# A decoder layer in one kernel: two expert steps placed between the second pair's attention operations

## The chip, the cores and the metric

The kernel runs on one core of one Trainium2 chip. The time is device microseconds of one execution; lower is better.

## The reference

Input `x` is 2 x 1024 tokens of 256 numbers. Three residual blocks follow one another, each fed by a layer norm of its input. The third is a mixture of experts with 64 experts, six per token, at most 128 tokens per expert:

```python
x = x + ssd_block(_layernorm(x))            # state-space scan, chunks of 64, 8 heads of 64
x = x + xattn(_layernorm(x), ctx)           # softmax(x ctx^T) ctx, 77 context rows
x = x + ffn(_layernorm(x))
# ffn
scores = softmax(xf @ gate_w.T)
_, idx = top_k(scores + gate_b, 6)
order = argsort(idx.reshape(-1)); pos = rank of a token within its expert
xb = zeros((64, 128, 256)).at[se, pos].set(xf[tok], mode='drop')
h = silu(xb @ w1.T) * (xb @ w3.T)           # per expert, inner width 176
yb = h @ w2.T
y = zeros_like(xf).at[tok].add(yb[...] * weight)
z = (silu(xf @ ws1.T) * (xf @ ws3.T)) @ ws2.T   # shared expert, inner width 352
return y + z
```

All arithmetic of the reference is in float32.

## The kernel before

The 2048 tokens are taken in four groups of 512, each of four tiles of 128 tokens. Each engine has its own instruction list, written out by hand in order, and engines wait for one another by counting semaphores. `rounds` (L416) fixes the order: `front(0)`, then `scan(g)` and `tail_and_front(g, g + 1)` for the groups 0 to 2, then `finale(3)` for the last group (`LAST` is 3).

For every token tile GpSimd scatters the token's row (its 256 normed numbers, its 64 scores and its own number) to the DRAM table `expert_rows`, one indirect DMA for each of the six choices (L716). The slots come from `ranks` (TensorE, L1918 and L1919) and `place` (VectorE, L1428 to L1440).

After that the experts are worked off in steps. A step of an expert loads its up and down weights (`load_expert`, L598 and L599, two DMAs of 496 and 48 KB) and its 128 rows (`load_rows`, L595, 160.5 KB), turns the rows (`rows_in`, TensorE, L1963), copies them (`rows_out`, ScalarE, L1043), multiplies up (`up`, TensorE, L1975, 12 matmuls with their weight loads), applies the gate (`gates`, L1051 and L1052; `product`, L1533 and L1534), multiplies down (`down`, L1986 and L1987), weighs (`weigh`, L1545) and adds the result to DRAM by an indirect DMA (`add_early` or `add_rows`, GpSimd).

Six experts that are already full after the first two groups are the early steps 0 to 5. They stand within `finale`, between the operations of the last group; steps from 6 on are in a long loop behind it. That loop needs the complete table, so SyncE waits at L639 for the last scatter before it loads the rows of steps 6 and 7.

In `finale` the four tiles are taken as two pairs, `early` (0, 1) and `late` (2, 3). A pair goes through attention score, softmax (`softmax`, ScalarE, L979), turned probabilities (`turn_probs`, L1863), attention (`attend`, L1870), its output sum on VectorE (`attention_out`, L1361), the norm for the router (`router_rows`, VectorE, L1118), its turn (`turn_xf`, by the helper `blocks`, L1635), `logits` (L1883), `choose` and `ranks`. On VectorE the order around the change is: `choose(early)`, `attention_sums(late)`, `place(early)`, `attention_out(late)`, `keep_weight` of steps 0 to 2 (L1526), `router_rows(late)`. On GpSimd, `finale` ends the scatters of group 2, then sends one scatter of group 3, takes the square root for the second pair's router norm, and sends the rest of group 3's scatters with four scatter-adds between and behind them.

PSUM has eight banks: `A`, `B`, `C` and `DD`, two each. The up matmuls of a step go to `B[step.odd()]`; the turned rows and the result of an early step go to `A`.

SyncE waits in `scan(LAST)` for the output sum of group 2 and stores it. It then waits for the list of full experts, reads six numbers from it (`entry`), waits for the last scan matmul, and issues the twelve weight loads. After three more waits it issues the six row loads:

```python
sp.wait_ge(s_full.sem, s_full.of(0))
full = [entry(q) for q in range(FIRST)]
sp.wait_ge(m_y.sem, m_y.of(LAST))
for q in range(FIRST):
    load_expert(q, full[q])
sp.wait_ge(t_yg.sem, t_yg.of(LAST))
sp.wait_ge(s_sumsq.sem, s_sumsq.of(LAST))
for b in range(2):
    sp.wait_ge(sent[b].sem, sent[b].of(0))
for q in range(FIRST):
    load_rows(q, full[q])
```

Of the kernel before, what the change touches and what calls it, by code (L numbers as in the profile page):

```python
# [104 lines left out]
def decoder_layer(nc, x, cst, picks, lnwb, w_in, conv_w, conv_b, rows8, skip_w, norm_w, w_out, ctx_in, ctx_t,  # L105
# [14 lines left out]
    with ExitStack() as ctx:  # L120
# [305 lines left out]
            return (DD if g == LAST and t < 2 else B)[t % 2]  # L426

        def turned_xf(g, t):
            return (DD if g == LAST else B)[t % 2]

        def shared_banks(g, n):

            return DD if g == LAST else (A[n % 2], B[n % 2])

        def pair_end(t):
            return t // 2 * 2 + 2
# [64 lines left out]
        def _(sp):  # L501
# [44 lines left out]
            def scan(g):  # L546

                if g:
                    sp.wait_ge(m_sc.sem, m_sc.of(g - 1))
                if g:  # L550
                    sp.wait_ge(m_att.sem, m_att.of(g - 1))
                sp.dma_start(ctx_s[:], ctx_in[g]).then_inc(ctx_loaded.sem, 16)
                sp.dma_start(ctx_t_s[:], ctx_t[g]).then_inc(ctx_loaded.sem, 16)
                if g:
                    store_out(g - 1)
                if g == 0:
                    for t in range(TILES):
                        sp.wait_ge(m_rows.sem, m_rows.of(g, 2 * t + 2))
                        fill_rows(8 * t, 8 * t + 4)
                        sp.wait_ge(m_y.sem, m_y.of(g, t + 1))  # L560
                        fill_rows(8 * t + 4, 8 * t + 8)
# [38 lines left out]


            sp.wait_ge(s_full.sem, s_full.of(0))
            full = [entry(q) for q in range(FIRST)]
            sp.wait_ge(m_y.sem, m_y.of(LAST))
            for q in range(FIRST):
                load_expert(q, full[q])
            sp.wait_ge(t_yg.sem, t_yg.of(LAST))
            sp.wait_ge(s_sumsq.sem, s_sumsq.of(LAST))
            for b in range(2):
                sp.wait_ge(sent[b].sem, sent[b].of(0))  # L610
            for q in range(FIRST):
                load_rows(q, full[q])

            sp.wait_ge(s_elist.sem, s_elist.of(0))
            n_active = number_of(sp, slice(LIST, LIST + 1), FIRST + EXPERTS, FIRST)
# [248 lines left out]
        def _(act):  # L864
# [181 lines left out]
            def gates(step):  # L1046
                act.wait_ge(m_h.sem, step.of(m_h))
                if step.needs(4):
                    act.wait_ge(s_hx.sem, step.of(s_hx, 4))
                b, up = step.buf(), B[step.odd()]  # L1050
                act.activation(h1[:, b, 0, :], up[:, 0:P], ACT.Silu).then_inc(s_h1.sem, 1)  # L1051
                act.activation(h1[0:TAIL, b, 1, :], up[0:TAIL, 2 * P:3 * P], ACT.Silu).then_inc(s_h1.sem, 1)  # L1052

# [6 lines left out]
            def finale(g):  # L1060
                early, late = PAIRS
                step = [Step(None, j) for j in range(FIRST)]
                scan(g)
                out_side(g, None, early)
                rows_to_score(g, early)
                out_side(g, None, late)
                softmax(g, early)
                probs_over(g, early)
                rows_to_score(g, late)
                route_in(g, early)  # L1070
                route_exp(g, early)
                softmax(g, late)
                probs_over(g, late)
                rows_out(step[0], 0)
                rows_out(step[1], 0)
                route_in(g, late)
                route_exp(g, late)
                gates(step[0])
                gates(step[1])
                shared_act(g, 0)  # L1080
                rows_out(step[2], 0)
                gates(step[2])
                shared_act(g, 1)
                rows_out(step[3], 0)
                gates(step[3])
                shared_act(g, 2)
                rows_out(step[4], 0)
                gates(step[4])
                rows_out(step[5], 0)
                gates(step[5])  # L1090
# [8 lines left out]
        def _(dve):  # L1099
# [428 lines left out]
            def product(step):  # L1528
                dve.wait_ge(s_h1.sem, step.of(s_h1))
                if step.needs(4):  # L1530
                    dve.wait_ge(m_yo.sem, step.of(m_yo, 4))
                b, up = step.buf(), B[step.odd()]
                dve.tensor_tensor(hx[:, b, 0, :], h1[:, b, 0, :], up[:, P:2 * P], ALU.mult).then_inc(s_hx.sem, 1)  # L1533
                dve.tensor_tensor(hx[0:TAIL, b, 1, :], h1[0:TAIL, b, 1, :], up[P // 2:P // 2 + TAIL, 2 * P:3 * P],  # L1534
                                  ALU.mult).then_inc(s_hx.sem, 1)
# [94 lines left out]
        def _(pe):  # L1630
# [333 lines left out]
                ins.then_inc(t_xb.sem, 1)  # L1964

            def up(step):
                q, b = step.slot(), step.odd()
                pe.wait_ge(w_in_e[q].sem, step.round(w_in_e[q]))
                pe.wait_ge(s_xbt.sem, step.of(s_xbt))
                if step.needs(2):  # L1970
                    pe.wait_ge(s_hx.sem, step.of(s_hx, 2))
                for n in range(3):
                    for k in range(KD):
                        w = up_weights(q, k, n)
                        ins = pe.matmul(B[b][0:w.shape[1], n * P:(n + 1) * P], w, xb_t[:, step.buf(), k, :],  # L1975
                                        start=(k == 0), stop=(k == KD - 1))
                ins.then_inc(m_h.sem, 1)

# [44 lines left out]
            def finale(g):  # L2023
# [38 lines left out]
                attention_score(g, 2)  # L2062
                logits(g, early)
                attention_score(g, 3)
                turn_probs(g, late)
                attend(g, late)
                ranks(g, early)
                pe.wait_ge(s_x2.sem, s_x2.of(g, 2))
                rows_in(step[0], 0)
                up(step[0])  # L2070
                rows_in(step[1], 0)
                up(step[1])
                turn_xf(g, late)
# [90 lines left out]
```

## Time and profile before

| | us |
|---|---|
| median of 3 runs | 479.22 |
| the three runs | 475.82, 479.22, 479.44 |
| the profiled execution's own time | 475.85 |
| its span, first to last instruction | 474.0 |
| mean granted TensorE clock, share of full | 0.911 |

Every number of the trace is from the one profiled execution, in us from the start of its span. The engines are PE (TensorE matmul), PEld (TensorE weight load), DVE (VectorE), ACT (ScalarE), POOL (GpSimd) and SP (SyncE); SPq stands for DMAs and other instructions in SyncE's own list. L with a number is a line of the kernel. The names of buffers that share memory are mixed up in the rows: expert weights show as `m_s`, `raw` or `conv`, expert rows as `y_off` or `xdec`, the turned rows as `xdec`, the step's inner values as `xdt`, its result as `zs`.

### The profile page before, as it was taken

Reading aid. Unit: us, or ns where it says so; the run is one execution under the profiler, and the core shown is the slowest. Engines: PE = TensorE matmul, PEld = TensorE weight load, DVE = VectorE, ACT = ScalarE, POOL = GpSimd, SP = SyncE. Lnnn points to the kernel's source line nnn. Section 1 sums busy time; section 2 is a strip of 40 time slices with the busy share of each in tenths; the row PEclk is TensorE's granted clock in tenths of the full one; section 3 lists DMA queues with packets and bytes.
Section 4 is the critical chain, followed back from the end, with each engine's and each line's share of the span. In section 5 each row is a group of like instructions: output and inputs, shape, how many; then the busy total and the mean of one; then the engine's idle time right before and its main releaser. Section 6 shows DMA issues by size and latency. Waiting matters only on the chain.

```text
span 474.0 us, 8112 instructions
## 1 busy us (share of the span) xinstructions
PE 406.6 (86%) x2164; PEld 284.1 (60%) x2164; DVE 274.6 (58%) x934; ACT 214.2 (45%) x579; POOL 226.3 (48%) x238
## 2 busy tenths in 40 slices
PE   0988999899899989989998988999689989999800
PEld 0346777654686755458775545788575567777600
DVE  3686646679953577896448578764636233444400
ACT  1557835574943556586264565823213103323200
POOL 3221651130344566735355375976657764553630
PEclk9996899999799989988999899799659999999955
DMA  8502370590101125010010001001920669998235
GB/s 255 175 1 70 132 268 2 186 306 12 28 1 44 57 77 179 3 25 1 1 47 2 1 5 28 0 3 47 294 76 4 161 169 284 261 279 253 71 65 114
DMA packets 37077, 47.25 MB, mean 100 GB/s; under 512 B 10183, under 2 KB 31988, under 8 KB 36560
## 3 DMA queue, kind: packets, MB, share of 16 engines
q1 hardware_dynamic: 28416, 42.38, 28.4%
q0 software_dynamic: 8624, 4.43, 5.5%
q8 instruction: 16, 0.26, 0.2%
q14 instruction: 21, 0.17, 0.1%
HBM read 29.07 MB, written 36.16 MB: 138 GB/s over the span
## 4 chain that ended last, share of the span: by engine, by line
PE 60%; DVE 13%; ACT 7%; issue 5%; DMA 4%; POOL 3%; SPq 3%; POOLq 0%; DVEq 0%; ACTq 0%
PE bank L1975 8%; PE bank L1782 6%; PE bank L1662 5%; PE bank L1933 4%; PE bank L1775 4%; PE bank L1675 4%; PE bank L1987 3%; PE bank L1817 3%; PE bank L1986 2%; PE bank L1635 2%; PE bank L1763 2%; PE bank L1963 2%; PE bank L1741 2%; ACT m_s L946 2%; DMA y_off<-expert_rows 2%
## 5 line engine op out<-in xcount | busy, mean ns | idle before, releaser
L716 POOL DMA_INDIRECT expert_rows<-xf,slot_i x96 | 100.6, 1048 | 34.5 <-issue 26.7
L1158 DVE SCALAR_TENSOR_TENSOR conv<-raw,conv_w_s,conv 128x512 f32<-128x512 f32 x60 | 44.7, 750 | 14.2 <-ACT conv L895 12.8
L727 POOL TENSOR_TENSOR xdec<-xdt,e_end 128x512 f32<-128x512 f32 x15 | 21.7, 1445 | 53.4 <-issue 34.2
L1675 PE MATMUL bank<-xnt,w_in_s 128*128 128x512 f32 x80 | 40.6, 648 | 1.0 <-ACT xnt L876 1.0
L946 ACT ACTIVATE m_s<-bank,cum 128x128 f32<-128x128 f32 x128 | 35.0, 398 | 8.2 <-PE bank L1741 8.0
L734 POOL TENSOR_TENSOR y_off<-y_off,zs 128x512 f32<-128x512 f32 x12 | 18.9, 1573 | 35.0 <-DVE y_off L1302 35.0
L1782 PEld LDWEIGHTS bank<-xdt,m_s 128*128 128x128 f32 x256 | 31.3, 197 | 0.3
L1782 PE MATMUL bank<-xdt,m_s 128*128 128x64 f32 x256 | 31.5, 277 | 0.0
L1817 PE MATMUL bank<-w_out_s,yg_t 128*128 128x256 f32 x128 | 29.8, 380 | 0.0
L1662 PE MATMUL bank<-w_in_s,xnt 128*128 128x512 f32 x64 | 28.5, 595 | 1.2 <-ACT zs L883 1.2
L1043 ACT ACTIVATE xdec<-bank 128x256 f32<-128x256 f32 x28 | 10.8, 385 | 41.4 <-PE bank L1963 41.3
L1975 PE MATMUL bank<-xdec,m_s 128*128 128x128 f32 (+1 forms) x180 | 25.4, 295 | 2.2 <-ACT xdec L1043 1.1
L1675 PEld LDWEIGHTS bank<-xnt,w_in_s 128*128 128x128 f32 x80 | 16.3, 213 | 16.8 <-issue 15.0
L894 ACT ACTIVATE raw<-bank 128x512 f32<-128x512 f32 x20 | 12.0, 598 | 31.2 <-PE bank L1675 29.6
L1975 PEld LDWEIGHTS bank<-xdec,m_s 128*128 128x128 f32 (+1 forms) x180 | 23.4, 205 | 3.3 <-issue 3.3
L1817 PEld LDWEIGHTS bank<-w_out_s,yg_t 128*128 128x128 f32 x128 | 23.4, 190 | 2.7
L836 POOL DMA_INDIRECT second_sum<-zs,tab_s x10 | 15.4, 1540 | 17.6 <-DVE zs L1545 9.0
L1775 PEld LDWEIGHTS bank<-skip_diag,conv 128*128 128x128 f32 x128 | 18.7, 225 | 7.2 <-issue 7.2
L1898 PE MATMUL bank<-xf_t,ws_s 128*128 128x512 f32 (+1 forms) x48 | 23.0, 602 | 0.0
L1277 DVE TENSOR_TENSOR m_s<-m_s,gm 128x1024 f32<-128x1024 f32 x16 | 22.8, 1425 | 0.0
L1904 PE MATMUL bank<-xf_t,ws_s 128*128 128x512 f32 (+1 forms) x48 | 22.6, 592 | 0.0
L1933 PE MATMUL bank<-ws_s,hs 128*128 128x256 f32 (+1 forms) x96 | 22.4, 382 | 0.0
(218 smaller groups left out, 903.9 us busy)
## 6 DMA issues: line engine op xcount, KB each, us to landing
m_s<-w_main SPq DMA_DIRECT2D x16, 496.0 KB, 4.0
expert_rows<-blank SPq DMA_DIRECT2D x8, 642.0 KB, 4.8
y_off<-expert_rows SPq DMA_DIRECT2D x22, 160.5 KB, 4.1
expert_rows<-blank SPq DMA_DIRECT2D x4, 802.5 KB, 9.4
raw<-w_main SPq DMA_DIRECT2D x6, 496.0 KB, 4.1
conv<-w_main SPq DMA_DIRECT2D x6, 496.0 KB, 3.4
x_s<-x SPq DMA_DIRECT2D x4, 512.0 KB, 4.6
out<-o_s SPq DMA_DIRECT2D x4, 512.0 KB, 2.9
```

The lines of the kernel that those rows point to most:

```text
L716: pool.indirect_dma_start(out=rows_dram, out_offset=bass.IndirectOffsetOnAxis(ap=slot_i[:, b, t, k:k + 1], axis=0), in_=xf[:, b, t, :], in ...
L946: ins = act.activation(m_s[:, t, h, :], DD[half][:, j * P:(j + 1) * P], ACT.Relu, scale=-1.0, bias=cum[:, t, h:h + 1])
L1158: dve.scalar_tensor_tensor(out=conv[:, c, :], in0=raw[:, c, j:j + GROUP], scalar=conv_w_s[:, c, j:j + 1], in1=conv[:, c, :], op0=ALU.mult, ...
L1277: dve.tensor_tensor(m_s[:, t], m_s[:, t], gm[:, t, :].unsqueeze(1).to_broadcast([P, HEADS, P]), ALU.mult).then_inc(s_m.sem, 1)
L1662: ins = pe.matmul(DD[t % 2][:], xnt[:, k, t * P:(t + 1) * P], w_in_s[:, k, 0:INNER], start=(k == 0), stop=(k == KD - 1))
L1675: ins = pe.matmul(DD[c % 2][:], w_in_s[:, k, INNER + c * P:INNER + (c + 1) * P], xnt[:, k, :], start=(k == 0), stop=(k == KD - 1))
L1775: pe.matmul(B[t % 2][:, c * P:(c + 1) * P], conv[:, c, t * P:(t + 1) * P], skip_diag[:, c, :], start=(c == 0), stop=False)
L1782: ins = pe.matmul(B[t % 2][:, h * HEAD:(h + 1) * HEAD], m_s[:, t, h, :], xdt[:, t, h * HEAD:(h + 1) * HEAD], start=False, stop=(h == HEADS ...
L1817: ins = pe.matmul(half_bank(A, t), yg_t[:, t % 2, k, :], w_out_s[:, k, :], start=(k == 0), stop=(k == INNER // P - 1))
L1898: ins = pe.matmul(into[0][0:hi - lo, :], ws1_s[:, k, lo:hi], xf_t[:, k, :], start=(k == 0), stop=(k == KD - 1))
L1933: ins = pe.matmul(half_bank(C, t % 2), hs[0:hi - lo, n, t * P:(t + 1) * P], ws2_s[0:hi - lo, n, :], start=(n == 0), stop=(n == len(SB) - 1))
L1975: ins = pe.matmul(B[b][0:w.shape[1], n * P:(n + 1) * P], w, xb_t[:, step.buf(), k, :], start=(k == 0), stop=(k == KD - 1))
```

## The change

Within `finale`, TensorE takes `rows_in(step[0])` and `up(step[0])` ahead of `turn_probs(late)`, so that the first of the early steps stands between the fourth attention score and the second pair's probabilities, and the second after `ranks(early)`. Before, both stood after `ranks(early)`. ScalarE's copy `rows_out(step[0])` moves ahead of the second pair's softmax. The up matmuls of all early steps go to the banks `DD`; the second pair's turned router rows and the shared expert's matmuls of the last group go to `B`. SyncE no longer stores group 2's output in `scan(LAST)`: it reads two numbers, loads the weights and then the rows of steps 0 and 1, stores, and then for each of the steps 2 to 5 reads the number, loads weights and rows.

```diff
         def turned_xf(g, t):
-            return (DD if g == LAST else B)[t % 2]
+            return (DD if g == LAST and t < 2 else B)[t % 2]
 
         def shared_banks(g, n):
 
-            return DD if g == LAST else (A[n % 2], B[n % 2])
+            return B if g == LAST else (A[n % 2], B[n % 2])
+
+        def raised(step):
+
+            return (DD if step.early() else B)[step.odd()]
...
-                if g:
+                if g and g < LAST:
                     store_out(g - 1)
...
             sp.wait_ge(s_full.sem, s_full.of(0))
-            full = [entry(q) for q in range(FIRST)]
+            full = [entry(q) for q in range(2)]
             sp.wait_ge(m_y.sem, m_y.of(LAST))
-            for q in range(FIRST):
+            for q in range(2):
                 load_expert(q, full[q])
             sp.wait_ge(t_yg.sem, t_yg.of(LAST))
             sp.wait_ge(s_sumsq.sem, s_sumsq.of(LAST))
             for b in range(2):
                 sp.wait_ge(sent[b].sem, sent[b].of(0))
-            for q in range(FIRST):
+            for q in range(2):
                 load_rows(q, full[q])
+            store_out(LAST - 1)
+            for q in range(2, FIRST):
+                e = entry(q)
+                load_expert(q, e)
+                load_rows(q, e)
...
-                b, up = step.buf(), B[step.odd()]
+                b, up = step.buf(), raised(step)
...
                 route_exp(g, early)
+                rows_out(step[0], 0)
                 softmax(g, late)
                 probs_over(g, late)
-                rows_out(step[0], 0)
                 rows_out(step[1], 0)
...
-                        ins = pe.matmul(B[b][0:w.shape[1], n * P:(n + 1) * P], w, xb_t[:, step.buf(), k, :],
+                        ins = pe.matmul(raised(step)[0:w.shape[1], n * P:(n + 1) * P], w, xb_t[:, step.buf(), k, :],
...
                 attention_score(g, 3)
+                pe.wait_ge(s_x2.sem, s_x2.of(g, 2))
+                rows_in(step[0], 0)
+                up(step[0])
                 turn_probs(g, late)
                 attend(g, late)
                 ranks(g, early)
-                pe.wait_ge(s_x2.sem, s_x2.of(g, 2))
-                rows_in(step[0], 0)
-                up(step[0])
                 rows_in(step[1], 0)
                 up(step[1])
```

## Rows read from the trace of the kernel before

**Rows 1.** The page: the span, and the chain that ended last by engine.

```profile
span 474.0 us, 8112 instructions
...
PE 60%; DVE 13%; ACT 7%; issue 5%; DMA 4%; POOL 3%; SPq 3%; POOLq 0%; DVEq 0%; ACTq 0%
```

**Rows 2.** The chain that ended last, 326 to 346: start, duration, what.

```profile
326.41 0.39 SPq L544
...
331.46 0.36 SPq L598
...
338.00 7.79 DMA y_off<-expert_rows
```

**Rows 3.** TensorE's timeline, 335 to 354: start, duration; idle before it in brackets.

```profile
335.42 1.12 PE L1635 MATMUL bank<-cs,xl 128*128 128x128 f32 x4 [3.03 <-DVE xl L1118]
336.83 1.11 PE L1635 MATMUL bank<-cs,xf 128*128 128x128 f32 x4 [0.29 <-DVE xf L1118]
...
340.19 1.08 PE L1847 MATMUL bank<-ctx_t_s,xl_t 128*128 128x77 f32 x4
342.19 0.80 PE L1863 MATMUL bank<-cs,probs 128*77 128x128 f32 x2 [0.92 <-ACT probs L979]
...
344.92 0.26 PE L1918 MATMUL bank<-chosen,lt_b 128*128 128x64 bf16 x1
...
345.93 0.66 PE L1963 MATMUL bank<-cs,y_off 128*128 128x128 f32 x2 [0.59 <-DMA y_off<-expert_rows]
347.15 2.90 PE L1975 MATMUL bank<-xdec,m_s 128*128 128x128 f32 x12 [0.57 <-ACT xdec L1043]
...
353.74 1.06 PE L1635 MATMUL bank<-cs,xf 128*128 128x128 f32 x4
```

**Rows 4.** Stretches of 1 us: busy time of each engine, granted clock, DMA share, GB/s.

```profile
260.00:261.00 1.00, 0.48 (x3) 0.35 (x3) 0.42 (x5) 0.71 (x5) 0.70 (x2) 0.54 0.03 1
...
263.00:264.00 1.00, 1.00 (x3) 0.40 (x2) 0.00 (x0) 0.00 (x0) 0.00 (x0) 0.75 0.00 0
...
335.00:336.00 1.00, 0.58 (x3) 0.55 (x4) 0.79 (x4) 0.00 (x0) 0.76 (x2) 0.59 0.90 307
...
355.00:356.00 1.00, 1.00 (x7) 1.00 (x8) 0.00 (x0) 0.22 (x1) 0.95 (x1) 0.67 0.03 1
```

**Rows 5.** VectorE's timeline, 324 to 351.

```profile
324.14 0.14 DVE L1469 TENSOR_SCALAR e_list_i<-bank 1x6 int32<-1x6 f32 x1
...
345.38 0.23 DVE L1428 SCALAR_TENSOR_TENSOR fits<-bank,chosen 128x64 f32<-128x64 f32 x1 [1.01 <-PE bank L1919]
...
350.88 0.73 DVE L1118 TENSOR_SCALAR xf<-x,mv,rstd 128x256 f32<-128x256 f32 x2
```

**Rows 6.** GpSimd's timeline, 341 to 384.

```profile
341.63 0.97 POOL L716 DMA_INDIRECT expert_rows<-xf,slot_i  x1 [0.30 <-issue]
347.40 0.97 POOL L716 DMA_INDIRECT expert_rows<-xf,slot_i  x1 [4.80 <-DVE slot_i L1440]
...
383.83 0.97 POOL L716 DMA_INDIRECT expert_rows<-xf,slot_i  x1 [0.31 <-issue]
```

**Rows 7.** SyncE's waits, 290 to 400: total, times, longest.

```profile
SPq L639 <- DMA expert_rows<-xf,slot_i: 5.7, 1, 5.7
```

**Rows 8.** SyncE's timeline, 384 to 402.

```profile
386.20 0.88 SPq L595 DMA_DIRECT2D xdec<-expert_rows  x2
```

**Rows 9.** DMA issues of 384 to 388: count, KB each, median us to landing.

```profile
xdec<-expert_rows SPq DMA_DIRECT2D x2, 160.5 KB, 3.1
```

**Rows 10.** The chain that ended last, 390 to 392.

```profile
390.77 0.78 PE bank L1963 x4
391.54 0.16 issue
391.70 1.57 PE bank L1975 x12
```

**Rows 11.** ScalarE's timeline: the last sum of squares, and the first pair's last exponential.

```profile
328.60 0.20 ACT L963 ACTIVATION_READ_ACCUMULATOR square<-y_off 128x1 f32 x1
...
341.32 0.20 ACT L1007 ACTIVATION_READ_ACCUMULATOR xf<-bank,neg_max 128x1 f32 x1
```

More of the change, by code:

```diff
@@ L1531, in product @@
                     dve.wait_ge(m_yo.sem, step.of(m_yo, 4))
-                b, up = step.buf(), B[step.odd()]
+                b, up = step.buf(), raised(step)
                 dve.tensor_tensor(hx[:, b, 0, :], h1[:, b, 0, :], up[:, P:2 * P], ALU.mult).then_inc(s_hx.sem, 1)
@@ L1966, in up @@
             def up(step):
-                q, b = step.slot(), step.odd()
+                q = step.slot()
                 pe.wait_ge(w_in_e[q].sem, step.round(w_in_e[q]))
```

## The prediction

> **What bounds the kernel now.** I began with the page's shares of the chain that ended last: TensorE has 60% of it, every other engine 13% or less, so what counts is when TensorE gets on [rows 1]. The change touches only the last group, so next I read the chain from 326 us on. The reader is to see that it leaves TensorE there: SyncE issues the store of the group before at 326.41, only then reads six expert numbers, issues the first weight load at 331.46 and the first load of expert rows at 338.00, which lands after 7.79 us, at 345.79 [rows 2]. TensorE's own timeline shows what that cost: the turn of step 0's rows stands at 345.93 with 0.59 us idle before it, each of the steps 0 and 1 then takes 1.22 us from the start of its turn to the start of its up matmuls (the turn, 0.66, and the wait for ScalarE's copy, 0.57) and 2.90 us of up matmuls, and the turn of the second pair's rows for the router comes at 353.74 [rows 3]. Two other idle places are seen there: 3.03 us before 335.42 (VectorE's normed rows are awaited) and 0.92 us before 342.19 (ScalarE's softmax).
>
> Third, the granted clock. It is 0.59 in the slice from 335 to 336, so the clock fell at about 335.2, behind those 3.03 us of idleness, and it is 0.67 in the slice from 355 to 356, so it came back at about 355.7 [rows 4]. All matmuls between the two are at 1.2 GHz of the 2.4 GHz.
>
> Last, the queues beside TensorE, to see what is nearly as late as it is. VectorE places the first pair's ranks at 345.38, then does the second pair's attention output and three weight columns, and normalizes the second pair's router rows at 350.88, 2.9 us ahead of TensorE's need at 353.74 [rows 3, 5]. GpSimd ends its scatters of the third group at 342.6, waits 4.80 us for the first pair's slots, starts at 347.40, and from there on sends one piece after the other: the last of them, 36 us later, at 383.83, still with only 0.31 us of issue before it [rows 6]. SyncE waits 5.7 us for that last scatter [rows 7] and issues the rows of steps 6 and 7 at 386.20 [rows 8], two loads in 0.88 us, landing 3.1 us after issue [rows 9], thus at 389.3 and 389.8. TensorE turns them at 390.77 and about 391.2, and the first matmul of the long loop is at 391.70 [rows 10]. So GpSimd's chain is 1.4 us from the critical path, and its head hangs on the ranks of the first pair, which TensorE computes.
>
> **The change, part by part.** (1) SyncE. The list of full experts is written at 324.14 [rows 5]. Six numbers took from 326.80 to 331.46, 0.78 us each; twelve weight loads took 331.46 to 338.00, 0.54 us each [rows 2]. New: two numbers, to about 325.9; four weight loads, to 328.1; then the wait for the last sum of squares, 328.80 [rows 11]; so rows 0 and 1 are issued at about 328.9 and 329.5, 9.1 us earlier than now. Ahead of them are 1.1 MB of weights and not 3.3 MB. Their landing is bounded by 3.1 us after issue (rows with an empty queue) and 7.79 us (with all six experts ahead), 332 to 337.3 [rows 2, 9]; I take 333, nearer to the first. Even the late end is 4 us before TensorE wants them. The store is issued at about 330.1 and not 326.41; its readers are the first scatter-add on GpSimd and the output sum on VectorE, both over 30 us later: nothing. Experts 2 to 5 now go number, weights, weights, row, some 2.4 us each: the last row is issued at about 339.6, where now it is 341. Nothing.
>
> The Trainium skill, "DMA: Bandwidth & Descriptors", section "Anatomy of one DMA — SWDGE (gpsimd) path", has a fit of 2.0 us plus the bytes at 436 GB/s for one transfer; for a load of 160.5 KB that would be an estimate of 2.4 us, where the row above has 3.1 us. With either, the rows are there long before they are needed.
>
> (2) TensorE. After the fourth score (340.19, 1.08 us, end 341.27) step 0 follows, and not the second pair's probabilities. Its wait on the first pair's attention output is long met. Its turn and its up matmuls take 1.22 + 2.90 = 4.12 us at the low clock [rows 3], so the probabilities are turned at 345.4 and not 342.19: later by 3.2 us. What this covers: the idle 0.92 us before 342.19, and the 0.59 us before 345.93 are gone. What it costs: everything that hangs on the probabilities and the ranks is 3.2 us later, which is parts 4 and 5.
>
> (3) ScalarE. Its copy of step 0's rows stands ahead of the second pair's softmax. ScalarE is free at 341.5 [rows 11], the turn ends at 341.9, the copy takes 0.39 us or so, and the softmax is done near 343.1, under the up matmuls that run to 345.4. Hidden; without that cover it would be 0.7 us.
>
> (4) The second pair. Ranks of the first pair: 344.92 + 3.2 = 348.1. VectorE places them at 348.6, and its unbroken row of work from there to 350.88 shifts too, so the second pair's rows are ready to turn at about 354.1 plus half of 0.73, 354.5. TensorE meanwhile has step 1 to do: ranks done 348.5, plus 4.12 gives 352.6, then it idles 1.9 us. The turn comes at 354.5 and not 353.74, later by 0.7 us [rows 3, 5]. The wait for the rows from memory is removed, and VectorE's chain takes its place. If the clock comes back at the same 355.7, this +0.7 is all on TensorE's path up to the long loop, whose steps 0 to 5 have the same work in both orders. The other banks cost nothing: the second pair's turn, the shared matmuls and the up matmuls merely exchange two pairs of banks, and each first use lies behind a read that is already waited for.
>
> (5) GpSimd and the rows of steps 6 and 7. The head of its queue moves from 347.40 to 350.6. In 36 us of back-to-back scatters there is no idle place to absorb it [rows 6]. The last scatter is then at 387.0, SyncE is released at 389.4 in place of 386.2, the rows land at 392.5 and 393.0. TensorE took them at 390.77 and about 391.2, which had 1.4 us to spare [rows 8 to 10]. So 3.2 - 1.4 = **+1.8 us** at the start of the long loop. In that loop TensorE is the bound up to the end, so nothing gives this back. TensorE's own +0.7 lies inside it. Since the two waits run side by side, the sum is the larger, not both.
>
> Sum: 475.85 + 1.8 = 477.6 us against the profiled execution (span 474.0 and 1.85 us around it). The three runs have 475.82, 479.22 and 479.44: the profiled one is like the fastest and the median is 3.4 us above it. With the same step on the median I forecast **481.0 us**.
>
> **Rivals.** A, the clock comes back before step 0's up matmuls. Now the clock stays low over a stretch with pauses of 0.3 to 0.9 us, and comes back after TensorE worked without a pause from 351.05 on. In the new order it works without one from 336.83 to 341.9. If the clock is back by 342, up takes 1.57 us as for step 6 [rows 10], the probabilities and attention take half, and the ranks come only 0.3 us later than now. The turn at 353.74 could come 2 us earlier, but the rows of steps 6 and 7 land 0.3 later than now: the gain is capped at 1.4 - 0.3 = 1.1 us, 478.1 us (474.7 for the profiled one). Against it: the 0.5 us pause for ScalarE's copy comes at once, and the idleness before 335.42 is unchanged.
>
> The Trainium skill, "TensorE: Matmul & The Clock Gate", section "What's actually happening", says that the throttled state is the default and that activity releases it. By that rule moving step 0 into an idle place would bring the clock back sooner, which is this rival. The trace agrees in direction, not in place: the clock came back behind the longest unbroken work [rows 4].
>
> B, GpSimd's chain is hidden. The slower executions have 3.4 us more, whose place no row shows. If TensorE reaches the long loop that much later in them, GpSimd has 4.8 us to spare, and only part 4 counts: +0.7, or nothing when the clock comes back between 345.4 and 352 and shortens step 1 and what follows: 479.2 to 479.9 us.
>
> C, clearly slower: the clock falls or stays low once more. TensorE now idles 1.9 us before 354.5, and 1.8 us where it awaits the rows of step 6. A low stretch of the trace, 260.1 to 263.5 [rows 4], costs half of its 3.4 us, 1.7 us. With one such stretch in either place: 1.8 + 1.7 = +3.5, 482.7 us; in both +5.2, 484.4 us. It decides from the point where the clock after 355.7, or between 388 and 396, is below full. For it: the clock fell behind 3.03 us of idleness at 335.2. Against: the idle times here are shorter.
>
> D, it doesn't do what it says: step 0's rows land after 341.3, as other waits hold SyncE. Then the probabilities wait too. With the landing of now, 345.8, all of part 2 shifts by another 4.6 us: 485.6 us. The 4 to 8 us of margin of part 1 speak against it.
>
> **Chances.** Forecast (+1 to +2.5) 0.43; A 0.22; B 0.15; C 0.16; D 0.04. A measurement of this kernel can tell about 1% (4.8 us) from no change. Forecast, B and nearly all of A lie within it; A with a median that falls on the short kind of execution is faster, 0.07; C with two low stretches, C or the forecast with a median on a still longer kind, and D are slower, 0.16; same 0.77. The range takes in A with half of the 3.4 us between executions, 478.1 - 1.7 = 476.4, and C with both stretches, 484.4. The forecast's own range is 480.2 to 481.7.
>
> **What would show it.** Row loads issued near 329; the turn of step 0 near 341.2 with no DMA wait; ranks of the first pair near 348; an idle place of some 2 us before the second pair's router turn, ended by VectorE; GpSimd's first scatter of this group near 350.6; SyncE released by it near 389.4; the first turn of the long loop ended by a DMA, near 392.5. The prediction is wrong if the clock is full in the slice from 342 to 345, if that last wait is not there, or if the turn of the second pair is earlier than 353.7.

## The result, and the profile after

| | before | changed kernel |
|---|---|---|
| median of 13 executions each, us | 479.44 | 479.21 |
| lowest and highest, us | 470.93, 492.26 | 475.74, 490.41 |
| ratio of the changed kernel to before, 95% interval | | 1.0085 (1.005 to 1.0121) |
| ratio in a second comparison (e2) | | 1.0006 (0.9968 to 1.0043) |
| ratio of the kernel before to itself (e1) | 1.0023 (0.9966 to 1.0081) | |

The first ratio alone says slower by 0.85%. It leaves out disturbed executions, that is, those more than 1.5% above the fastest of the same kernel, and one execution of before at 470.93 set that bound low. All executions of this study together, 111 of before and 26 of the changed kernel, have medians of 478.04 and 478.03 us and means of 479.40 and 479.38 us. So in time the two kernels can't be told apart: no change within 1%.

The profiled execution of the changed kernel took 490.41 us. The page shows the span and the chain's shares by engine:

```profile
span 488.6 us, 8112 instructions
...
PE 61%; DVE 15%; ACT 6%; issue 5%; POOL 3%; DMA 3%; SPq 1%; POOLq 0%; DVEq 0%; ACTq 0%
```

The span is 14.6 us longer than that of [rows 1], but the change has no part in most of it: the turn of the second pair's rows for the score, which both kernels reach with the same work on TensorE, stands at 347.76 and not at 335.42. Of these 12.3 us, 11.6 are there already at GpSimd's 25th scatter (251.37 for 239.79), long before the first instruction that the change moves. Up to the turn the granted clock is 0.92 in place of 0.94, and TensorE is busy for 309.3 us in place of 300.1. From here on I count from that turn. S is the stretch from it to the first up matmul of the long loop. It is 391.70 - 335.42 = 56.28 us before and 405.37 - 347.76 = 57.61 us after, so **the place of the change is 1.33 us longer**.

TensorE's timeline of the changed kernel over the same work as [rows 3]; start, duration, and in brackets the idle time before it:

```profile
347.76 1.01 PE L1644 MATMUL bank<-cs,xl 128*128 128x128 f32 x4 [3.02 <-DVE xl L1127]
...
353.40 0.63 PE L1972 MATMUL bank<-cs,y_off 128*128 128x128 f32 x2
354.60 2.90 PE L1984 MATMUL bank<-xdec,m_s 128*128 128x128 f32 x12 [0.57 <-ACT xdec L1052]
357.29 0.63 PE L1872 MATMUL bank<-cs,probs 128*77 128x128 f32 x2
358.07 1.22 PE L1879 MATMUL bank<-ctx_s,probs_t 77*128 77x256 f32 x4
359.14 0.20 PE L1927 MATMUL bank<-chosen,lt_b 128*128 128x64 bf16 x1
...
360.24 1.57 PE L1984 MATMUL bank<-xdec,m_s 128*128 128x128 f32 x12 [0.57 <-ACT xdec L1052]
365.42 1.12 PE L1644 MATMUL bank<-cs,xf 128*128 128x128 f32 x4 [3.61 <-DVE xf L1127]
366.58 1.97 PE L1892 MATMUL bank<-gate_s,xf_t 128*128 128x64 f32 x8
368.34 3.73 PE L1907 MATMUL bank<-xf_t,ws_s 128*128 128x512 f32 x4
```

Step 0's turn stands at +5.6 with no wait for rows; the probabilities are at +9.5 where they were at +6.8, and the first pair's ranks at +11.4 where they were at +9.5. Then a new idle place opens: 3.61 us, ended by VectorE's router rows. The turn behind it is at +17.7, slightly earlier than before (+18.3). But the shared expert's four matmuls (L1907) behind it take 3.73 us and not 1.94, which is the low clock. The stretches of 1 us show it, with the columns of [rows 4], the granted clock third from the right:

```profile
348.00:349.00 1.00, 0.77 (x4) 0.29 (x2) 0.49 (x3) 0.57 (x2) 0.82 (x2) 0.53 1.01 316
358.00:359.00 1.00, 0.93 (x4) 0.85 (x5) 0.00 (x0) 0.23 (x2) 0.00 (x0) 0.85 0.00 0
364.00:365.00 1.00, 0.00 (x0) 0.00 (x0) 0.27 (x3) 0.00 (x0) 0.83 (x1) 1.00 0.00 0
365.00:366.00 1.00, 0.58 (x3) 0.56 (x4) 0.68 (x3) 0.00 (x0) 0.87 (x1) 0.56 0.03 1
371.00:372.00 1.00, 1.00 (x3) 0.48 (x2) 0.90 (x8) 0.73 (x4) 0.69 (x2) 0.53 0.03 6
```

Where [rows 4] have one low stretch of 20.5 us, there are two here: from about +0.3 to +10.5, and, from the end of the 3.61 us of idleness on, from +17.4 to +24.2. In this profile the clock came back 10 us earlier, and then it was lost once more.

VectorE's timeline shows who held the router turn; compare [rows 5]:

```profile
359.45 0.23 DVE L1437 SCALAR_TENSOR_TENSOR fits<-bank,chosen 128x64 f32<-128x64 f32 x1 [2.74 <-PE bank L1928]
...
363.36 0.15 DVE L1535 COPY weight<-y_off 128x1 f32 x1 [0.88 <-issue]
...
364.88 0.15 DVE L1535 COPY weight<-y_off 128x1 f32 x1 [0.61 <-issue]
364.95 0.73 DVE L1127 TENSOR_SCALAR xf<-x,mv,rstd 128x256 f32<-128x256 f32 x2
```

It waits 2.74 us for the ranks, where it waited 1.01 us, and is then 5.50 us from the ranks to the router rows, as before (345.38 to 350.88). GpSimd starts at +13.7 and not +12.0, and has no idle place in the run of scatters that follows, here its first and its last, as in [rows 6]:

```profile
361.48 0.97 POOL L725 DMA_INDIRECT expert_rows<-xf,slot_i  x1 [6.54 <-DVE slot_i L1449]
...
397.86 0.97 POOL L725 DMA_INDIRECT expert_rows<-xf,slot_i  x1 [0.30 <-issue]
```

SyncE's timeline answers to [rows 2, 8]. Row loads 0 and 1 are issued at 341.35, 6.4 us ahead of the start of S, the last of the six at 351.59, and the rows of steps 6 and 7 at 400.23:

```profile
341.35 0.85 SPq L599 DMA_DIRECT2D y_off<-expert_rows  x2
342.26 0.43 SPq L548 DMA_DIRECT2D out<-o_s  x1
...
351.59 0.33 SPq L599 DMA_DIRECT2D y_off<-expert_rows  x1
...
400.23 0.88 SPq L599 DMA_DIRECT2D xdec<-expert_rows  x2
```

At the start of the long loop the chain of the changed kernel reads as [rows 10] do, with no DMA in it: those rows did not land last. They were near it. The trace has the two loads landing at 403.01 and 404.30, 2.8 and 3.5 us after their issue, and TensorE turns them at 404.43 and 404.77, so the second had 0.5 us to spare.

```profile
404.43 0.78 PE bank L1972 x4
405.21 0.15 issue
405.37 1.57 PE bank L1984 x12
```

### The profile page after: what moved, and what is told of

It is laid out like the page before. It is cut to its first block, busy times and chain, and to the rows that moved or that the text cites. A ratio compares the mean times of both kernels' runs of the same rounds, so it can differ in the third digit from the quotient of the medians.

```text
span 488.6 us, 8112 instructions
## 1 busy us (share of the span) xinstructions
PE 415.1 (85%) x2164; PEld 288.3 (59%) x2164; DVE 274.6 (56%) x934; ACT 213.9 (44%) x579; POOL 225.2 (46%) x238
## 4 chain that ended last, share of the span: by engine, by line
PE 61%; DVE 15%; ACT 6%; issue 5%; POOL 3%; DMA 3%; SPq 1%; POOLq 0%; DVEq 0%; ACTq 0%
PE bank L1984 7%; PE bank L1791 7%; PE bank L1671 5%; PE bank L1784 4%; PE bank L1942 4%; PE bank L1684 4%; PE bank L1826 4%; PE bank L1996 3%; PE bank L1644 3%; PE bank L1772 2%; PE bank L1907 2%; PE bank L1995 2%; PE bank L1762 2%; PE bank L1892 2%; PE bank L1972 2%
## 5 line engine op out<-in xcount | busy, mean ns | idle before, releaser
L725 POOL DMA_INDIRECT expert_rows<-xf,slot_i x96 | 99.5, 1036 | 36.2 <-issue 25.7
L1684 PE MATMUL bank<-xnt,w_in_s 128*128 128x512 f32 x80 | 44.4, 701 | 1.0 <-ACT xnt L885 1.0
L955 ACT ACTIVATE m_s<-bank,cum 128x128 f32<-128x128 f32 x128 | 35.0, 405 | 17.2 <-PE bank L1750 17.1
L1791 PE MATMUL bank<-xdt,m_s 128*128 128x64 f32 x256 | 34.7, 295 | 0.6 <-DVE m_s L1286 0.6
L1791 PEld LDWEIGHTS bank<-xdt,m_s 128*128 128x128 f32 x256 | 34.4, 213 | 1.1 <-DVE m_s L1286 0.7
L1984 PE MATMUL bank<-xdec,m_s 128*128 128x128 f32 (+1 forms) x180 | 24.1, 285 | 2.2 <-ACT xdec L1052 1.1
L1784 PEld LDWEIGHTS bank<-skip_diag,conv 128*128 128x128 f32 x128 | 20.4, 242 | 8.0 <-issue 8.0
L1907 PE MATMUL bank<-xf_t,ws_s 128*128 128x512 f32 (+1 forms) x48 | 24.8, 642 | 0.0
L1984 PEld LDWEIGHTS bank<-xdec,m_s 128*128 128x128 f32 (+1 forms) x180 | 22.2, 195 | 3.2 <-issue 3.2
L1784 PE MATMUL bank<-skip_diag,conv 128*128 128x128 f32 x128 | 23.9, 345 | 0.0
L1292 DVE TENSOR_TENSOR state<-bank,state 128x256 f32<-128x256 f32 x15 | 6.3, 421 | 29.4 <-PE bank L1772 29.4
```

Source lines behind the costliest of these rows:

```text
L725: pool.indirect_dma_start(out=rows_dram, out_offset=bass.IndirectOffsetOnAxis(ap=slot_i[:, b, t, k:k + 1], axis=0), in_=xf[:, b, t, :], in ...
L955: ins = act.activation(m_s[:, t, h, :], DD[half][:, j * P:(j + 1) * P], ACT.Relu, scale=-1.0, bias=cum[:, t, h:h + 1])
L1684: ins = pe.matmul(DD[c % 2][:], w_in_s[:, k, INNER + c * P:INNER + (c + 1) * P], xnt[:, k, :], start=(k == 0), stop=(k == KD - 1))
L1784: pe.matmul(B[t % 2][:, c * P:(c + 1) * P], conv[:, c, t * P:(t + 1) * P], skip_diag[:, c, :], start=(c == 0), stop=False)
L1791: ins = pe.matmul(B[t % 2][:, h * HEAD:(h + 1) * HEAD], m_s[:, t, h, :], xdt[:, t, h * HEAD:(h + 1) * HEAD], start=False, stop=(h == HEADS ...
L1907: ins = pe.matmul(into[0][0:hi - lo, :], ws1_s[:, k, lo:hi], xf_t[:, k, :], start=(k == 0), stop=(k == KD - 1))
```

## The experiments

All are read by S, as the time of an execution is moved much more by what lies outside: the turn where S starts stands between 333.3 and 348.3 us in the fourteen profiles of this study, with the same TensorE work ahead of it (but for the matmuls added in e8, e10 and e12), and what follows S takes 80.1 to 85.8 us. The columns: the ranks of the first pair, the second pair's router turn, the issue of the rows of step 6 (all from the start of S), the wait of the loop's first turn for a DMA, the time within S at the low clock (from 3 us ahead of S), and S. Each row is one profiled execution. e5 and e9 were executed only once, so they have no ratio.

| run | ranks | router turn | rows 6 issued | DMA wait | low clock | S |
|---|---|---|---|---|---|---|
| before | 9.50 | 18.32 | 50.78 | 0 | 20.5 | 56.28 |
| e1, before again | 9.49 | 17.67 | 52.22 | 0 | 23.9 | 57.32 |
| changed | 11.38 | 17.66 | 52.47 | 0 | 17.1 | 57.61 |
| e2, changed again | 12.08 | 18.50 | 53.38 | 0 | 23.9 | 58.67 |
| e3, loads only | 9.50 | 16.22 | 50.81 | 0.93 | 13.7 | 54.82 |
| e4, order only | 16.53 | 22.96 | 57.84 | 0 | 30.7 | 63.68 |
| e5, changed, weights later | 11.39 | 16.32 | 52.52 | 1.37 | 15.8 | 57.05 |
| e6, loads only, adds later | 9.50 | 17.55 | 47.97 | 0 | 23.9 | 57.27 |
| e7, turn first | 9.50 | 15.91 | 50.78 | 1.45 | 14.6 | 55.34 |
| e8, loads only, filled | 6.70 | 14.98 | 48.15 | 0 | 10.2 | 53.07 |
| e9, changed, adds later | 11.28 | 17.56 | 50.08 | 0 | 17.1 | 57.28 |
| e10, changed, filled twice | 8.00 | 14.28 | 49.13 | 1.24 | 1.9 | 53.46 |
| e11, turn first, adds later | 9.49 | 15.91 | 46.23 | 0 | 13.7 | 53.34 |
| e12, e11 filled | 6.63 | 13.24 | 43.58 | 0 | 3.4 | 50.68 |

Where the loop's first turn waits for a DMA, the second turn waits too, and the first up matmul comes 0.3 to 0.5 us behind that second turn. The 54.57 and 54.88 us that the expectations of e6 and e11 name for e3 and e7 end at the second turn; to the first up matmul it is 54.82 and 55.34 us.

**e1, e2: both kernels once more.** No edit.

> The kernel before, unchanged, once more. The stretch S runs from the start of the second pair's turn for the attention score to the first up matmul of the long loop: 56.28 us in the first profile of before, 57.61 us in that of after. Theory 1 (the change costs 1 to 2 us by GpSimd's later start and VectorE's later rows): S is near 56.3 again, within 1.5 us as the clock falls. Theory 2 (the spread between executions, from the places where the clock falls, is all there is): S of the same kernel moves by 1.5 us or more, and the ratio of this kernel to itself misses 1 by up to 1%.

> The changed kernel, unchanged, once more. Theory 1: S near 57.6, GpSimd's first scatter of the group 1.5 to 3.2 us later than before counted from the start of S, the ratio to before between 1.002 and 1.008. Theory 2: S anywhere in 55 to 59, the ratio between 0.99 and 1.01 with no fixed side.

S of one kernel moves by about 1 us, with the time at the low clock. That is less than the 1.5 us that the second theory wanted, but near it, and the ratios (e1 1.0023, e2 1.0006) have no side. At equal time at the low clock, 23.9 us in e1 and e2, the changed kernel's S is 58.67 - 57.32 = 1.35 us longer, and the first two profiles differ by as much. Both theories hold in part: in these four profiles the change costs over 1 us at its place, about as much as S of one kernel moves, and the kernel's time can't show it. In e1 the turn of step 0 came without a wait for rows, so the 0.59 us wait of [rows 3] is itself no fixed cost.

**e3: loads only.** SyncE's new order and the new banks stay; on the other two engines

```diff
-                rows_in(step[0], 0)
-                up(step[0])
                 turn_probs(g, late)
                 attend(g, late)
                 ranks(g, early)
+                rows_in(step[0], 0)
+                up(step[0])
                 rows_in(step[1], 0)
...
-                rows_out(step[0], 0)
                 softmax(g, late)
                 probs_over(g, late)
+                rows_out(step[0], 0)
```

> Only SyncE's new order and the other banks; TensorE and ScalarE keep the order of before, with both steps behind the first pair's ranks. Theory 1: the 0.59 us wait for the rows is gone and nothing else shifts, so S is 0.6 us shorter than before, 55.7, GpSimd starts as before, the ratio is 0.997 to 1.000. Rival (the earlier loads themselves do the harm, by disturbing the transfers of that time): S longer than before, 56.8 or more.

S is 54.82, shorter than expected, as the clock came back earlier (+14.1 for +20.2). The loads do no harm to S. The chain at the loop shows something else, which [rows 10] did not: once TensorE is early, the rows behind GpSimd's last scatter land last.

```profile
395.41 0.98 POOL expert_rows L725
396.40 0.31 issue
396.70 2.08 DMA expert_rows<-xf,slot_i
...
399.06 2.45 DMA xdec<-expert_rows
401.51 0.04 issue
401.55 0.44 PE bank L1972 x2
```

The reader sees scatter, its landing 2.08 us later, SyncE's load, its landing 2.45 us later, and TensorE. The ratio was 1.003 (0.9983 to 1.0078), which doesn't show the shorter S.

**e4: order only.** The new order on TensorE and ScalarE; SyncE stores and loads as before.

```diff
-                if g and g < LAST:
+                if g:
                     store_out(g - 1)
...
-            full = [entry(q) for q in range(2)]
+            full = [entry(q) for q in range(FIRST)]
```

> Only the new order on TensorE and ScalarE, with the other banks; SyncE stores first and loads all weights ahead of all rows, as before. Theory 1: step 0's turn now waits for the rows, which land 10.4 us after the start of S, 4.6 us later than TensorE is ready; the second pair and GpSimd shift by 7 to 8 us, S is 61 to 64, the ratio 1.010 to 1.016. Rival (the probabilities have slack and the long loop is not bound by GpSimd): S under 59.

Step 0's turn waited as expected:

```profile
351.88 0.66 PE L1967 MATMUL bank<-cs,y_off 128*128 128x128 f32 x2 [4.12 <-DMA y_off<-expert_rows]
```

Ranks at +16.5, S 63.68, ratio 1.012 (1.0048 to 1.0192). The new order can't be had without the new loads.

**e5: weights later.** In the changed kernel, on VectorE:

```diff
-                for s in step[0:3]:
-                    keep_weight(s, list_entry(s))
                 router_rows(g, late, 2)
+                for s in step[0:3]:
+                    keep_weight(s, list_entry(s))
```

> The changed kernel with the three weight columns of steps 0 to 2 behind the second pair's router rows on VectorE. Theory 1 (VectorE's unbroken row behind the ranks sets the second pair's router turn): that turn comes 2.3 us earlier counted from the start of S than in the changed kernel (17.7 and 18.5), at 15.4 to 16.2, with TensorE's idle place ahead of it down from 3.6 to about 1.3 us; S falls by less than that, to 56 to 57.5, as the rows of step 6 then land last and the first turn of the long loop is ended by a DMA. Rival (TensorE's order alone sets it): the turn stays at 17.7 or later.

The router turn came 1.3 us earlier than in the first profile and not 2.3 us, since VectorE now waits 1.12 us for the root from GpSimd, which the weight columns had covered. S fell by 0.6 us, and SyncE's rows, issued as in the changed kernel, are now last. So VectorE's row behind the ranks does set the router turn, but at once two other bounds stand close behind it. TensorE's waits of the last group, total, times, longest:

```profile
PE bank L1644 <- DVE xf L1127: 2.7, 2, 2.3
...
PE bank L1972 <- DMA xdec<-expert_rows: 1.4, 1, 1.4
```

**e6, e9: adds later**, in e3's kernel and in the changed kernel. On GpSimd all six early scatter-adds go behind the last scatter:

```diff
-                scatter(g, range(1, TOP * 2 + 1))
-                add_early(step[0])
-                scatter(g, range(TOP * 2 + 1, TOP * 2 + 5))
-                add_early(step[1])
-                scatter(g, range(TOP * 2 + 5, TOP * 3 + 3))
-                add_early(step[2])
-                scatter(g, range(TOP * 3 + 3, TOP * TILES))
-                for s in step[3:]:
+                scatter(g, range(1, TOP * TILES))
+                for s in step:
                     add_early(s)
```

> The kernel of only the new loads (S 54.57, the first turn of the long loop waiting 0.93 us for rows behind GpSimd's last scatter), and GpSimd's early scatter-adds moved behind all scatters. Theory 1 (GpSimd's queue is what the long loop starts on): four adds of 1.9 us leave the queue ahead of the last scatter, SyncE issues the rows of step 6 some 7 us earlier, that wait is gone and S is 53.4 to 53.8 at the same course of the clock. Rival (the rows are late for another reason): S stays at 54.6.

> The changed kernel with GpSimd's early scatter-adds moved behind all scatters. The prediction's step (GpSimd's queue, started later, holds the rows of step 6 and with them the long loop): S falls by 1 us or more against 57.6 to 58.7 at a like course of the clock. The theory after the first profiles (TensorE's own path through the second pair's later rows and the low clock is the later of the two by 0.5 to 1 us): SyncE issues the rows of step 6 some 5 us earlier, yet S stays at 57.6 to 58.7.

e6 misses its number, because in its profile the clock was low for 23.9 us and TensorE, not the rows, was late; so it does not decide e3's case. At equal low time it equals the kernel before (57.27 and 57.32 us). e9 is clear: rows issued 2.4 us earlier than in the first profile of the changed kernel (not 5), at the same 17.1 us of low clock, and S 57.28 against 57.61, with the same plain start of the loop. So GpSimd's queue does not hold the changed kernel, on the one profile that there is. TensorE's rows at the loop:

```profile
389.67 0.78 PE L1966 MATMUL bank<-cs,xdec 128*128 128x128 f32 x4 [0.24 <-issue]
390.60 1.57 PE L1978 MATMUL bank<-xdec,conv 128*128 128x128 f32 x12 [0.15 <-issue]
```

**e7, e11: turn first.** The changed kernel with only the turn ahead of the probabilities; e11 adds the edit of e6.

```diff
                 rows_in(step[0], 0)
-                up(step[0])
                 turn_probs(g, late)
                 attend(g, late)
                 ranks(g, early)
+                up(step[0])
                 rows_in(step[1], 0)
...
-                rows_out(step[0], 0)
                 softmax(g, late)
+                rows_out(step[0], 0)
                 probs_over(g, late)
```

> The changed kernel, but only step 0's turn and copy stand ahead of the second pair's probabilities, its up matmuls behind the first pair's ranks. Theory 1: the turn (0.7 us) fits in the idle 0.92 us, ranks and GpSimd's start stay at 9.5 and 12.0 as before, the 0.57 us wait for the copy goes, the router turn comes 1.2 to 1.8 us earlier than before, at 16 to 17, and S is 54.3 to 55. Rival (any work at that place costs the second pair): ranks at 10.2 or later, S over 56.

> The kernel with only the turn of step 0 ahead (S 54.88, of which 1.45 us wait for rows at the long loop), and the scatter-adds behind all scatters. If GpSimd's queue is what caps this order: the wait is gone, S 53.3 to 53.7 at the same course of the clock, ratio to before 0.992 to 0.998. Rival (as with only the loads, the clock decides and the adds are not seen): S 55 or more.

TensorE's timeline of e7: the turn fits in the idle place, which shrinks from 0.92 to 0.50 us, the ranks stay, and the up matmuls follow them without a wait.

```profile
340.98 0.63 PE L1972 MATMUL bank<-cs,y_off 128*128 128x128 f32 x2
342.11 0.80 PE L1872 MATMUL bank<-cs,probs 128*77 128x128 f32 x2 [0.50 <-ACT probs L988]
...
345.02 0.24 PE L1928 MATMUL bank<-counts,ones_b 128*128 128x64 bf16 x1
345.07 2.91 PE L1984 MATMUL bank<-xdec,m_s 128*128 128x128 f32 x12
```

S is 55.34 with 1.45 us of waiting for rows, and 53.34 in e11, where that wait is gone; up to that wait both had 13.7 us of low clock. Here GpSimd's queue is the bound, and moving the adds gives 2.0 us, the wait and the 0.5 us behind it. The ratios: e7 1.0014 (0.9971 to 1.0058), e11 **0.9937 (0.9891 to 0.9983)**, the only kernel that beats before by S and by its interval at once, apart from e8. It is one of ten ratios, and e12, which has a still shorter S, does not repeat it.

**e8, e10, e12: filled.** Matmuls whose results nothing reads stand in the idle place ahead of S (e8 on e3's kernel, e12 on e11's), in e10 (changed kernel) also ahead of the router turn.

```diff
                 attend(g, early)
+                for _ in range(3):
+                    pe.matmul(DD[0][:], ident, w_in_s[:, 0, 0:INNER], start=True, stop=True)
                 turn_xl(g, 2)
...
                 up(step[1])
+                for _ in range(3):
+                    pe.matmul(B[0][:], ident, w_in_s[:, 0, 0:INNER], start=True, stop=True)
                 turn_xf(g, late)
```

> The kernel of only the new loads, and three matmuls of 128x512 into a free bank (results unused) in TensorE's 3.03 us of idleness ahead of S, some 2.6 us of work at full clock. Theory of the clock (the idleness is what makes the clock fall at S): the clock stays full through S, whose matmuls then take half, and S is 51 to 53.5, held by GpSimd's rows in part. Rival (the clock falls for another reason, as the small matmuls): low again from S on, S 54.5 or more.

> The changed kernel with three matmuls of 128x512 (results unused) in each of TensorE's two idle places, ahead of S and ahead of the second pair's router turn. If the change's cost is in part the clock, lost a second time in the idle place that it makes: the clock is low for less than 12 us between the start of S and the router turn plus 10, not 17 to 24, and S is 54 to 56. Rival (the cost is the order alone): S 57 or more although the clock is fuller.

> The last kernel plus the three idle-time matmuls ahead of S: the candidate that should beat both. If the gains add: S 51 to 53, ratio 0.985 to 0.995. If the clock falls elsewhere instead, S 53 or more and a ratio of 0.995 to 1.0.

In e8 the idle place is 0.45 us and the clock stays full at the start of S:

```profile
335.65 2.74 PE L2069 MATMUL bank<-w_in_s,cs 128*128 128x512 f32 x6
338.84 0.76 PE L1644 MATMUL bank<-cs,xl 128*128 128x128 f32 x4 [0.45 <-DVE xl L1127]
```

```profile
344.00:345.00 1.00, 0.94 (x4) 0.63 (x4) 0.95 (x11) 0.58 (x3) 0.78 (x1) 1.00 1.01 329
345.00:346.00 1.00, 0.92 (x7) 0.48 (x6) 0.79 (x7) 0.00 (x0) 0.91 (x1) 0.71 0.55 178
```

It fell at +6.6 instead, and came back at +17. So the idleness ahead of S is what takes the clock at S, and not the only thing that can. e10 kept it nearly to the end of S: ranks +8.0, S 53.46, of which 1.24 us are a wait for GpSimd's rows. So with the clock full the changed order does run into GpSimd's queue, as the prediction had it. In that wait the clock fell (+51.6), and the loop began at the low clock:

```profile
396.00:397.00 1.00, 0.65 (x2) 0.25 (x2) 0.15 (x1) 0.32 (x1) 0.00 (x0) 0.50 1.20 205
```

e12 has the shortest S, 50.68, as e11's and e8's gains add. Yet the times don't follow: e8 0.9877 (0.9791 to 0.9963), but with a median of 477.75 us beside 477.50 of before, as one execution at 468.23 leaves only two of its twelve to be compared; e10 0.9987 (0.994 to 1.0035), e12 0.9968 (0.9913 to 1.0024).

What lies outside S can be taken apart with the same traces, by TensorE's last pair of down matmuls and by GpSimd's last scatter-add, here in the kernel before and then in e10:

```profile
447.64 0.70 PE L1987 MATMUL bank<-xs,xdt 48*128 48x256 f32 x2
452.08 1.54 POOL L836 DMA_INDIRECT second_sum<-zs,tab_s  x1 [0.43 <-issue]
```

```profile
455.87 0.70 PE L1996 MATMUL bank<-xs,xdt 48*128 48x256 f32 x2
459.73 1.54 POOL L845 DMA_INDIRECT second_sum<-zs,tab_s  x1 [0.77 <-issue]
```

- **TensorE in the long loop.** From its first up matmul to that last pair it takes 55.9 us in all ten profiles without a DMA wait at the loop. In e3, e5, e7 and e10, with such a wait, it takes 57.5, 58.1, 57.0 and 58.2 us: the clock fell within 1.7 us of the loop's first turn and stayed low for 3.4 to 6.8 us. So with a wait for GpSimd's rows more is lost than its own length, and S does not show the rest.
- **The last scatter-add.** It is issued 2.3 to 8.0 us after that last pair (before 4.4, e2 7.6, e11 8.0), and from there every profile takes about 22 us to its end. In e2, e4, e5 and e11 the chain that ended last runs through scatter-adds for much of the loop, in e2 from 403.77 on.
- **Ahead of S.** In e12's profile the other two are as before (55.9 and 4.1 us) and S is 5.6 us shorter, but S starts 4.0 us later, so the span is only 2.0 us shorter.

Whether the later start in e12 is chance or the usual case I can't say from one profile, so a gain of 6 us in S that its ratio shows as 0.3% stays open.

## Why the prediction was right or wrong

It forecast 481.0 us, +1.8 us on the median, and no change within 1%. The median is 479.21, beside 479.44: within the range, and no change within 1%. The +1.8 us itself can't be tested by these times. Two of the prediction's own three signs of being wrong came true: the wait at the loop was not there, and in the first profile the second pair's turn came earlier than before, counted from the start of S. By steps:

- **SyncE's loads** (part 1): right. Rows 0 and 1 were issued 6.4 us ahead of the turn at S, 6.5 were worked out; the last row at +3.8, for +4.2. Rows 0 and 1 landed at 345.10 and 346.63, 3.8 and 4.8 us after their issue, where 4.1 or less was taken. They never held TensorE, and nothing in S waited for the later store. The fit that the prediction quotes from the Trainium skill ("DMA: Bandwidth & Descriptors", section "Anatomy of one DMA — SWDGE (gpsimd) path") is one for DMAs issued by GpSimd, and these are SyncE's. Its 2.4 us are less than what they took, and less than the 2.8 and 3.5 us of the rows of steps 6 and 7.
- **Step 0 in the idle place** (part 2): right in its mechanism, too large in its size. The turn stood at +5.6 (5.8 was worked out), the turn and up took what they were said to, but the ranks shifted by 1.9 us (e2: 2.6), not 3.2. In the first profile the attention matmuls took 1.22 us at the risen clock in place of 2.08. In e2 they took 2.08, as before. What the sum missed there is overlap: TensorE's operations start before the end that the timeline gives the one ahead. The turn stood 0.2 us earlier than the score's end, and the probabilities started 2.69 us after the up matmuls, not 2.90; I had added durations where I should have taken starts.
- **ScalarE's copy ahead of the softmax** (part 3): right, hidden under the up matmuls.
- **VectorE's chain takes the place of the wait for rows** (part 4): right in its mechanism, not in its +0.7 us. The idle place ended by the router rows is there (3.6 us, 2.1 us in e2, for 1.9), and e5 shows that VectorE's row sets its end. The turn behind it stood at +17.7 and +18.5, where +19.1 was worked out and the kernel before has +18.3 and +17.7.
- **GpSimd's queue gives the +1.8 us** (part 5): this is the step that failed. The queue shifted (+1.7 and +2.6 us for +3.2) and the rows of step 6 were issued later, but they did not land last: no profile of the changed kernel has a DMA wait at the loop, and in e9, with the adds out of the queue, S is the same within 0.33 us. The sum 3.2 - 1.4 had both terms off: the shift was 1.7 us, and the second load had 0.9 us to spare in the kernel before and not 1.4 (it landed at 390.22, 3.5 us after its issue, and was turned at 391.10), as the median of 3.1 us hid a 2.8 and a 3.5. In the changed kernel 0.5 and 0.9 us (e2) were left. What set the loop's start was TensorE's own path, through the router turn and the low clock, which the prediction had at +0.7. It cost 1.35 us at equal low time, and that this is of like size as the +1.8 is chance. The queue is a real bound only where TensorE is earlier: e3, e5, e7 and e10 wait 0.9 to 1.45 us for it. That TensorE is the bound of the long loop up to the end also failed in e2, where slow scatter-adds are.
- **Rival C, the clock lost again in the new idle place**: I gave it 0.16, and its mechanism came true in the first profile and in e9, low from about +17 to +24, but not in e2. Its other place, the wait for the rows of step 6, took the clock in e3, e5, e7 and e10. Rival A's came true in part too, the clock back at +10.5 in the first profile, after step 0's up matmuls and not before (e9 +10.0, e5 +10.6); in e2 it came back only at +25.5. Where both happened they nearly balance: 17.1 us of low clock in all, 20.5 and 23.9 before. The rule of the Trainium skill that the prediction quotes ("TensorE: Matmul & The Clock Gate", section "What's actually happening"), that activity releases the clock, agrees with that earlier return in three profiles of this order, and e2 does not show it.

What moved nothing in the prediction, and should have, is the spread: it read a step of 3.4 us between executions from three of them. The 111 spread over 21 us, 76 of them between 470 and 480 us and 32 above 482 us.

## What to carry to other kernels

Moving work into an idle place helps only by what fits there: the 0.7 us turn fits in the 0.92 us and costs no one, the 4.1 us of turn and up matmuls delay a chain that four engines pass on, and whose idle time reappears behind it. Before an engine's small slack (here GpSimd's queue, 1.4 us by a median landing and 0.9 us by the landing itself) is put down as the new bound, the bound engine's own path must be worked out to the same point with its clock, for the later of the two decides. And a change of 1 us in a kernel whose executions spread over 20 us is read from a stretch with fixed ends, over several profiles, not from the total; and the stretch must reach past the place where a wait can cost the clock, or it counts a gain that is lost just behind it.

## What the runs showed of the hardware

In 10 of the 11 profiles without a fill the clock fell within 0.5 us of the end of the 3.0 us of idleness ahead of S, and in e2 at +1.6. With that place filled to 0.45 us it fell at +6.6 (e8) and +7.0 (e12), or in e10 not until the loop. In the four profiles with an idle place of 0.9 to 1.45 us ahead of the loop's first turn it fell within 1.7 us of that turn; in the ten others it did not fall there. With the same program and the same idleness the low time in S was 20.5 or 23.9 us for the kernel before, 17.1 or 23.9 us for the changed one: one program has several courses of the clock, and the course moved S by 1 us.

Scatter-adds can take long to land. In the chain of the kernel before there is one, of 2.96 us. In e2 the chain behind S has nine, 2.8 to 7.7 us each and 48.3 us together, and in e11 seven, four of them 5.5 to 6.0 us. What makes them slow in one execution and not in another no run shows. From the chains of e2 and e11:

```profile
403.77 7.67 DMA second_sum<-zs,tab_s
...
412.44 6.33 DMA second_sum<-zs,tab_s
```

```profile
424.99 5.49 DMA out<-zs,tab_s
...
431.44 5.70 DMA out<-zs,tab_s
```
